# The tiles of a gated attention and mixture-of-experts kernel placed anew in SBUF

## What was changed

The declarations of the tiles are reordered: all small tiles first, then an unused tile of 120 words, then all large tiles, each of which is a multiple of 512 bytes long in its partition. No instruction, shape or wait is changed.

```diff
--- before.py
+++ after.py
@@ -64,6 +64,7 @@
 CONST = C_GW + KD * CW
 WCOLS = PIECE * (len(PIECES) - 1) + 512
 RING = 5
+PAD = 120
 EARLY = 7
 QUIET = 5
 
@@ -111,41 +112,18 @@
         th_ps = sim_ps
 
 
-        xs = sb("xs", [P, 2 * NB, D])
-        qk_sb = sb("qk_sb", [DC, 2 * DC + NB * NTOK])
-        w_qk = qk_sb[:, 0:2 * DC]
-        ctxT = qk_sb[:, 2 * DC:]
-        qT = sb("qT", [DC, NB * NTOK])
-        kT = sb("kT", [DC, NB * NTOK])
         const_sb = sb("const_sb", [P, CONST])
-        ident = const_sb[:, 0:P]
-        iota8 = const_sb[:, C_IOTA:C_IOTA + 8]
-        minus_half = const_sb[:, C_HALF:C_HALF + 1]
-        scal_sb = const_sb[:, C_SCAL:C_SCAL + 3]
-        gw_raw = const_sb[:, C_GW:C_GW + KD * CW]
-        idle = sb("idle", [P, 512], mybir.dt.bfloat16)
         tscal = sb("tscal", [P, 3])
         coef = sb("coef", [P, 4])
-        c_res, c_adj, c_ffn = coef[:, 1:2], coef[:, 2:3], tscal[:, 1:2]
         gw = sb("gw", [P, KD, 2 * CW], F32R)
         shared_w = sb("shared_w", [P, NB, 2])
-        raw = sb("raw", [P, RING, PIECE])
-        w_hi = sb("w_hi", [P, WCOLS], F32R)
-        w_lo = sb("w_lo", [P, WCOLS], F32R)
-        sim = sb("sim", [P, NB - 1, 2, NTOK])
-        work = sb("work", [P, 2, NTOK])
         top8 = sb("top8", [P, 2, 8])
-        th1 = sb("th1", [P, 2, NTOK])
-        adj = sb("adj", [P, 2, NTOK])
         st1 = sb("st1", [P, 2, 6])
         mv1 = sb("mv1", [P, NB, 2, 2])
         ln1 = sb("ln1", [P, NB, 4, 2])
         st2 = sb("st2", [P, 2, 6])
         mv2 = sb("mv2", [P, 2, 2])
         rs2 = sb("rs2", [P, 2, 2])
-        y = sb("y", [P, 2, D])
-        yT_hi = sb("yT_hi", [P, NB, 2 * NTOK], F32R)
-        yT_lo = sb("yT_lo", [P, NB, 2 * NTOK], F32R)
         lg = sb("lg", [P, 2, CW])
         lmax = sb("lmax", [P, 2, 8])
         lidx = sb("lidx", [P, 2, 8], U32)
@@ -155,14 +133,38 @@
         wts = sb("wts", [P, 2, 3])
         pick = sb("pick", [P, 2, 2, E])
         comb = sb("comb", [P, 2, E])
-        cT = sb("cT", [E, NTOK])
-        c_sb = sb("c_sb", [P, 2, NTOK])
         act_in = sb("act_in", [P, 1])
         act_out = sb("act_out", [P, 1])
-        silu_sb = sb("silu_sb", [P, 2, 512])
-        h32 = sb("h32", [P, 2, 512])
+        sb("pad", [P, PAD])
         h_hi = sb("h_hi", [P, 3, 512], F32R)
         h_lo = sb("h_lo", [P, 3, 512], F32R)
+        h32 = sb("h32", [P, 2, 512])
+        silu_sb = sb("silu_sb", [P, 2, 512])
+        yT_hi = sb("yT_hi", [P, NB, 2 * NTOK], F32R)
+        yT_lo = sb("yT_lo", [P, NB, 2 * NTOK], F32R)
+        w_hi = sb("w_hi", [P, WCOLS], F32R)
+        w_lo = sb("w_lo", [P, WCOLS], F32R)
+        raw = sb("raw", [P, RING, PIECE])
+        xs = sb("xs", [P, 2 * NB, D])
+        c_sb = sb("c_sb", [P, 2, NTOK])
+        sim = sb("sim", [P, NB - 1, 2, NTOK])
+        work = sb("work", [P, 2, NTOK])
+        th1 = sb("th1", [P, 2, NTOK])
+        adj = sb("adj", [P, 2, NTOK])
+        y = sb("y", [P, 2, D])
+        qT = sb("qT", [DC, NB * NTOK])
+        kT = sb("kT", [DC, NB * NTOK])
+        idle = sb("idle", [P, 512], mybir.dt.bfloat16)
+        cT = sb("cT", [E, NTOK])
+        qk_sb = sb("qk_sb", [DC, 2 * DC + NB * NTOK])
+        w_qk = qk_sb[:, 0:2 * DC]
+        ctxT = qk_sb[:, 2 * DC:]
+        ident = const_sb[:, 0:P]
+        iota8 = const_sb[:, C_IOTA:C_IOTA + 8]
+        minus_half = const_sb[:, C_HALF:C_HALF + 1]
+        scal_sb = const_sb[:, C_SCAL:C_SCAL + 3]
+        gw_raw = const_sb[:, C_GW:C_GW + KD * CW]
+        c_res, c_adj, c_ffn = coef[:, 1:2], coef[:, 2:3], tscal[:, 1:2]
 
 
         qk0_in, ctx_in, const_in = (sem(n) for n in ("qk0_in", "ctx_in", "const_in"))
```

## The program it belongs to

```python
# x: (4, 256, 256), ctx: (4, 256, 64)
Q, K = ctx @ Wq.T, ctx @ Wk.T                      # 4 heads, summed in sim
sim = einsum('bhnd,bhmd->bnm', Q, K) / (4 * 4)
thr = top_k(sim, 76)[0][:, :, -1:]
A = sigmoid(sim) * (sim >= thr)
A = (A + A.swapaxes(-1, -2)) * 0.5
x = x + tanh(g0) * ((1 - gamma) * layernorm(x) + gamma * A)
t = layernorm(x)
combine = top-2 softmax weights of t @ gate_w.T    # 8 experts
moe = sum_e combine_e * ((silu(t @ w_gate_e) * (t @ w_up_e)) @ w_down_e)   # inner width 176
sh = (silu(t @ sw_gate) * (t @ sw_up)) @ sw_down   # inner width 704
x = x + tanh(g1) * (moe + sh * sigmoid(t @ shared_gate_w))
```

## The kernel as it stood

| | |
|---|---|
| time, median of 3 runs (lowest, highest) | 179.52 us (179.48, 181.35) |
| profiled execution: time, span of the trace | 179.87 us, 178.1 us |
| mean granted TensorE clock | 0.977 |
| busy: PE, DVE, ACT, POOL | 165.8, 132.6, 72.6, 83.7 us |
| chain that ended last | PE 70%, DVE 25%, issue 2% |
| its costliest lines | PE gate L348 22%, PE down L386 21%, PE up L348 19%, DVE work L594 9%, DVE top L590 8% |
| matmuls of gate and up, L348 | 408 into gate, 384 into up |
| matmuls of down, L386 | 384 |

### Profiler output for the unedited kernel

The page is one execution under the profiler, slowest core; times in us unless marked ns, Lnnn a source line. Parts: engine busy times, 40 slices in busy tenths (PEclk is TensorE's granted clock), DMA queues, the critical chain, the costliest instruction groups (busy, mean ns, idle before and its releaser), DMA issues.

```text
span 178.1 us, 3579 instructions
## 1 busy us (share of the span) xinstructions
PE 165.8 (93%) x1316; PEld 154.5 (87%) x1317; DVE 132.6 (74%) x436; ACT 72.6 (41%) x133; POOL 83.7 (47%) x88
## 2 busy tenths in 40 slices
PE   7959478999999999999999999999999999999992
PEld 2434138999999999998999999998999999999991
DVE  0699987899977998999779997999487733333343
ACT  3499603854445353321342633302544143222240
POOL 2599829799399422540434214602543023333320
PEclk9995799999999999999999999999999999999998
DMA  4999742540000000400000003100000013000001
GB/s 141 297 404 305 230 123 70 169 88 4 0 0 4 6 0 0 90 3 0 4 0 2 4 0 48 40 4 0 0 4 2 0 20 72 2 4 0 0 0 59
DMA packets 4881, 9.77 MB, mean 55 GB/s; under 512 B 480, under 2 KB 3120, under 8 KB 4864
## 3 DMA queue, kind: packets, MB, share of 16 engines
q1 hardware_dynamic: 4816, 9.47, 18.1%
q0 software_dynamic: 48, 0.08, 0.1%
HBM read 7.98 MB, written 1.05 MB: 51 GB/s over the span
## 4 chain that ended last, share of the span: by engine, by line
PE 70%; DVE 25%; issue 2%; ACT 1%; POOL 1%; DVEq 0%; POOLq 0%
PE gate L348 22%; PE down L386 21%; PE up L348 19%; DVE work L594 9%; DVE top L590 8%; PE gate L395 2%; DVE xs L731 1%; DVE h L708 1%; DVE h L699 1%; PE misc L302 1%; PE misc L318 1%; PE misc L316 1%; PE misc L294 1%; ACT silu_sb L501 1%; PE up L277 1%
## 5 line engine op out<-in xcount | busy, mean ns | idle before, releaser
L810 POOL TENSOR_TENSOR h_lo<-h,h_hi 128x512 fp32r<-128x512 f32 x32 | 41.4, 1294 | 77.3 <-ACT h_hi L512 77.3
L512 ACT ACTIVATE h_hi<-h 128x512 fp32r<-128x512 f32 (+1 forms) x36 | 21.9, 608 | 48.4 <-DVE h L708 39.7
L348 PE MATMUL gate<-yT_hi,w_hi 128*128 128x256 f32 x136 | 36.0, 288 | 1.2 <-DVE h L708 0.6
L348 PE MATMUL gate<-yT_hi,w_lo 128*128 128x256 f32 x136 | 34.5, 278 | 0.0
L699 DVE TENSOR_TENSOR h<-gate,c_sb 128x512 f32<-128x512 f32 (+1 forms) x24 | 15.4, 642 | 22.9 <-ACT gate L499 20.9
L348 PE MATMUL up<-yT_hi,w_hi 128*128 128x256 f32 x128 | 32.3, 277 | 0.0
L348 PE MATMUL up<-yT_hi,w_lo 128*128 128x256 f32 x128 | 32.3, 277 | 0.0
L386 PE MATMUL down<-w_hi,h_hi 128*128 128x256 f32 x128 | 31.9, 283 | 0.0
L386 PE MATMUL down<-w_lo,h_hi 128*128 128x256 f32 x128 | 31.7, 281 | 0.0
L805 POOL TENSOR_TENSOR w_lo<-raw,w_hi 128x1024 fp32r<-128x1024 f32 (+1 forms) x13 | 29.8, 2301 | 1.0 <-DVE y L628 0.9
L348 PEld LDWEIGHTS gate<-yT_hi,w_hi 128*128 128x128 f32 x136 | 25.6, 188 | 2.1 <-issue 2.0
(11 more groups left out here) (126 smaller groups left out, 249.7 us busy)
## 6 DMA issues: line engine op xcount, KB each, us to landing
raw<-wpack SPq DMA_DIRECT2D x12, 512.0 KB, 4.4
xs<-x SPq DMA_DIRECT2D x4, 256.0 KB, 6.9
out<-xs SPq DMA_DIRECT2D x8, 128.0 KB, 2.1
c_sb<-cT SPq DMA_DIRECT2D x4, 128.0 KB
raw<-wpack SPq DMA_DIRECT2D x1, 256.0 KB, 2.6
qk_sb<-qk_in SPq DMA_DIRECT2D x1, 192.0 KB, 5.5
qk_sb<-qk_in SPq DMA_DIRECT2D x1, 96.0 KB, 2.5
const_sb<-const POOLq DMA_DIRECT2D x1, 80.0 KB, 3.6
```

What stands on the lines that cost most here:

```text
L348: last = pe.matmul(dst[s % 2][:, q * NTOK:(q + 1) * NTOK], w[:, wk], y_part[:, g, k * NTOK:(k + 1) * NTOK], start=(y_part is yT_hi and k = ...
L512: act.activation(h_hi[rows, s % 3, 0:cols], h32[rows, s % 2, 0:cols], ACT.Copy).then_inc(hhi_done, 1)
L810: pool.tensor_tensor(h_lo[:, s % 3, :], h32[:, s % 2, :], h_hi[:, s % 3, :].bitcast(F32), ALU.subtract).then_inc(hlo_done, 1)
```

## On the chip

The kernel now needs 1.4% more time.

| | before | after |
|---|---|---|
| time, median (lowest, highest), 6 runs each | 179.50 us (179.11, 181.35) | 182.50 us (182.03, 183.10) |
| ratio, with 95% interval | 1 | 1.0145 (1.0115 to 1.0175) |
| profiled execution: time, span | 179.87 us, 178.1 us | 182.03 us, 180.2 us |
| first gate matmul to the end of the span | 150.8 us | 154.0 us |

A forecast was written before the change was run, and what follows sets the result against it. The prediction took TensorE to bound the kernel from 40 us to the end. From 179.5 us it took 1.9 us for faster down matmuls and added back 0.2 us absorbed, giving 177.8 us, between 177.0 and 179.6.

The forecast's parts named there:

- TensorE sets the time of the main part: From 40 us to the end TensorE sets the time; from 140 to 160 us it is busy 20.00 of 20 us.
- a placement matters only through the pace of its matmuls: To the end of the kernel, a placement matters only where it changes how long one matmul takes.
- gate and down ran at two paces: In the earlier rows, gate and up matmuls take 113.3 ns each and down 118 ns; what differs is the addresses.
- the gain of down: Each of the 400 down matmuls gains about 4.7 ns, 1.9 us in all, nearly all on TensorE.
- The 0.2 us that it gave to waits of TensorE: Part of the gain absorbed where VectorE is close to full and gate already waited for h: 0.2 us taken off.
- The rival that came true: New yT_hi or h_hi addresses conflict with w_hi; 792 gate and up matmuls slow to 118 ns: 3.7 us more, 183.2 us; 0.07.

## Review

### Why the prediction was wrong

**The main cause.** The change put the tokens `yT`, the moving operand of the 792 gate and up matmuls, at the same place modulo 512 bytes as their stationary operand, the weights; before, the two were 64 bytes apart. At equal places a matmul of gate and up followed the last after 119.9 ns on average instead of 114.6, and the kernel took 182.50 us instead of 179.50. Two kernels show it in both directions: with yT alone moved off by 448 bytes in the new layout the time went from 182.5 back to 179.65 us (the kernel before took 179.70 us on that chip), and with yT alone moved by 64 bytes in the old layout it rose to 182.12 us. Two more show that it is the distance of the pair and not an address: with only the weights moved by 64 bytes the time was 179.43 us, and with all large tiles moved by 192 bytes together it stayed at 182.62 us. With yT and `h` 256 bytes from the weights it was no better, 182.75 us. These are the paces, as the mean distance between the starts of matmuls from the first gate matmul on (distances from 110 to 130 ns, so without waits), by how far the moving operand lies behind the stationary one, modulo 512; for down the moving operand is the weights and the stationary one `h`. The time of the last kernel is a single run:

| kernel | gate and up: offset, ns | down: offset, ns | time, us |
|---|---|---|---|
| before | 448, 114.6 | 480, 118.2 | 179.50 |
| after | 0, 119.9 | 0, 119.9 | 182.50 |
| all large tiles 192 bytes on | 0, 119.9 | 0, 119.9 | 182.62 |
| yT and h at 256 | 256, 119.9 | 256, 119.9 | 182.75 |
| before, with yT at 0 | 0, 119.8 | 480, 118.3 | 182.12 |
| after, with yT at 448 | 448, 115.2 | 0, 118.7 | 179.65 |
| after, with w at 64 | 448, 116.3 | 64, 116.5 | 179.43 |
| after, with yT at 32, h at 64 | 32, 117.3 | 448, 116.4 | 180.33 |

**The sum.** 792 x (119.9 - 114.6) ns = 4.2 us for gate and up and 400 x (119.9 - 118.2) ns = 0.7 us for down, 4.9 us. From the first gate matmul to the end the span grew by 154.0 - 150.8 = 3.2 us. The rest was given back where TensorE had waited: from the first gate matmul on, what the distances between starts exceed 130 ns by sums to 2.9 us in the profile before and to 1.3 us after, 1.6 us less, which leaves 3.3 us. Most of it, 1.2 us, lies at three places before where gate followed a block of down matmuls only after a gap. Two of these are the waits of gate for `h` of VectorE, 0.6 us of idle time together before and none after. At one of them, twelve down matmuls from 82.31 us were followed by gate at 84.21 us, 1.90 us later; after, with slower matmuls, by 1.44 us:

```profile
82.31 0.28 PE L386 MATMUL down<-w_hi,h_hi 128*128 128x256 f32 x1
...
84.21 0.36 PE L348 MATMUL gate<-yT_hi,w_hi 128*128 128x256 f32 x1 [0.32 <-DVE h L708]
```

```profile
82.60 0.28 PE L388 MATMUL down<-w_hi,h_hi 128*128 128x256 f32 x1
...
84.04 0.33 PE L350 MATMUL gate<-yT_hi,w_hi 128*128 128x256 f32 x1
```

With yT alone moved back by 448 bytes the wait for `h` is there again, 0.6 us; in the four kernels at 182 us and more it is absent.

**What was right.** The prediction said that TensorE sets the time of the main part (from 140 to 160 us it is busy for 20.00 of 20 us in both profiles), that a placement matters only through the pace of its matmuls, and that gate and down ran at two paces, 114.6 and 118.2 ns on average, by their addresses. The runs move both paces by the addresses alone.

**The step that failed: the gain of down.** The prediction gave each of the 400 down matmuls 4.7 ns, the distance between the two paces of the earlier trace rows, as if the new addresses would bring down to the pace of gate; the kernel would then take 177.8 us. No run shows this term: with `h`, yT and weights all at multiples of 512, matmuls of both kinds took 119.9 ns, which is 1.7 ns more for down than the 118.2 of before. The blocks also made the distance too large: the block of gate at 113.3 ns was faster than the mean, and over the whole kernel the means are 114.6 and 118.2 ns, 3.6 ns apart. Two paces at different addresses fit many mechanisms; they should have been read only as "addresses matter", with either sign. The sum had no term for where the two operands of a matmul lie against each other, and that is what the runs found to count. The forecast of 1.9 us less for down became 0.7 us more, and gate and up, for which it had no term, became 4.2 us slower. The 0.2 us that it gave to waits of TensorE, as lost gain, were 1.6 us, given back on the slower side.

**The rival that came true was under-weighted.** As its strongest way to slower the prediction named that the new addresses of yT or `h` and the weights meet in a conflict and gate and up slow to the pace of down, 792 x 4.7 ns and 183.2 us. The runs showed the slower pace of both kinds at equal places, 119.9 ns, though not directly that it is a conflict. The rival was sized close for gate and up (4.7 ns a matmul, measured 5.3), lacked the 0.7 us of down and the 1.6 us of waits given back, and came within 0.7 us of the measured time. It was given 7 chances in 100, and the range ended at 179.6 us. Nothing measured before the change spoke for so low a chance: neither pair shared its place modulo 512 (they were 64 and 32 bytes apart), so no trace showed what equal places cost, and the change gave both pairs equal places.

**What stays open.** Why equal places cost time was not shown: the mean of a weight load of up rose from 188 to 192 ns and that of its matmul from 277 to 283 ns, and no run took the weight load away, so the two were not told apart. The offset is also not all that sets the pace: 448 gave 114.6, 115.2 and 116.3 ns for gate, and down with an offset of 0 ran at 118.7 ns, not 120, where gate had another offset than down. The traces show that the pace also differs by the place in a block. With yT alone moved back, the first eight of a block of twelve down matmuls take 0.95 us, 119 ns each, and the last four 0.48 us, 120 ns each:

```profile
152.01 0.28 PE L390 MATMUL down<-w_hi,h_hi 128*128 128x256 f32 x1
...
152.96 0.64 PE L390 MATMUL down<-w_hi,h_lo 128*128 128x256 f32 x4
153.44 0.29 PE L352 MATMUL gate<-yT_hi,w_hi 128*128 128x256 f32 x1
```

Over all such blocks of that kernel, waits aside, the first four distances of down average 117.2 ns and the last four 120.1; gate and up after down begin with 120.4 ns for the first two and average 114.5 ns from the fifth on. So equal places gave 120 ns there as well, only after some matmuls. Why the pace follows late is not known, nor why the offsets of 64, 448 and 480 give different means. An offset of 128 was not tried, so whether the period is 256 bytes or 128 is not known.

### What to carry to other kernels

In a kernel bound by matmuls that reload their stationary operand each time, the placement of the two operands against each other is worth a trial: here equal places modulo 256 bytes cost gate and up 5.3 ns of 114.6, and 64 bytes of distance, by a move of either tile, took the loss of time away (179.65 and 179.43 us, against 182.50). Alignment of every large tile to 512 bytes was not a safe choice here: it gave both pairs equal places, and both kinds of matmul took 119.9 ns. Read the pace from the distance of the starts or from the number of matmuls in a fixed stretch, since busy share and granted clock look alike in the fast and the slow layout (20.00 of 20 us and 1.00 in both), and a matmul's duration differs only in its mean, 277 against 283 ns for up.

### What the runs showed of the hardware that was not expected

The pace of an fp32r matmul of 128x256 changed with the addresses alone: 113 ns in the best blocks, and 119.9 ns on average in the three kernels in which stationary and moving operand of both kinds agreed modulo 256 bytes, with a granted clock of 1.00 in the stretch compared. It came to its level only after some matmuls when the offset changed from one block to the next: with yT alone moved back, the first four distances of a block of down averaged 117.2 ns and the last four 120.1. Alike offsets in other places (a common shift of 192 bytes, a shift of 256 bytes of one of the two) gave the same mean of 119.9 ns to a tenth. VectorE, ScalarE and GpSimd, whose tiles were moved as well, showed no such effect: the 512-element product of gate and the combine weights on VectorE took 687 ns on average in both profiles and the search for the eight largest scores 414 before and 416 after, the split of `h` on GpSimd 1294 before and 1296 after, and the 512-element split on ScalarE 632 in both.
